# A transformer stack's turn in another order: mask matmul before the norm, first feed-forward turn rearranged

## What was changed

The mask matmul leaves `scores` and becomes a function `masks`, called in the turn before, in front of the norm's matmul, with its own wait for the bank's last reader. In stage 0, TensorE does the output projection straight behind the scores, the mean before the values projection and the variance at the turn's end, where it stood at the start of the next turn; ScalarE squares the deviations before it copies out the attention's result; VectorE adds the residual before it normalises the heads and centres before it rotates.

```diff
--- before.py
+++ after.py
@@ -1290,13 +1290,15 @@
                 last = mm(V_BANK[:, rows], Y[:, b, rows], wv[:, pair, :], start=True, stop=True)
             last.then_inc(v_done.sem, 1)
 
+        def masks(s, n):
+            if sub_done.any(s.turn, n):
+                pe.wait_ge(*sub_done.at(s.turn, n))
+            mm(SCORE_BANK, C["ident16"], C["mask16"], start=True, stop=False, skip_group_check=True)
+
         def scores(s, n):
             g, pair = n // 2, n % 2
             r = g % 2
             pe.wait_ge(*heads_in[r][pair].at(s.turn, HEADS_IN * (g // 2) + HEADS_IN))
-            if sub_done.any(s.turn, n):
-                pe.wait_ge(*sub_done.at(s.turn, n))
-            mm(SCORE_BANK, C["ident16"], C["mask16"], start=True, stop=False, skip_group_check=True)
             for odd in range(2):
                 for i in range(2):
                     for tile in range(4):
@@ -1376,10 +1378,10 @@
         def body(s):
             for t in s.range:
                 job, stage = s.stage(t)
-                if stage == 1:
-                    variance(s, job)
                 if t >= -1 and s.unit(t + 1):
                     scores(s, t + 1)
+                if stage == 0 and s.unit(t - 1):
+                    out_proj(s, t - 1)
                 if s.unit(t + 4):
                     project(s, t + 4)
                 if stage == 2:
@@ -1389,20 +1391,24 @@
                     up_value(s, t, job, 2)
                 if s.unit(t) and t >= 0:
                     turn_probs(s, t)
-                if t >= 0 and s.unit(t - 1):
+                if t >= 0 and stage != 0 and s.unit(t - 1):
                     out_proj(s, t - 1)
+                if stage == 0:
+                    mean(s, job)
                 if t >= -1 and s.unit(t + 1):
                     project_v(s, t + 1, job, stage)
+                if t >= -2 and s.unit(t + 2):
+                    masks(s, t + 2)
                 if s.unit(t + 4):
                     head_norm(s, t + 4)
-                if stage == 0:
-                    mean(s, job)
                 if stage in (1, 2):
                     up_gate(s, t, job, 0 if stage == 1 else 2)
                 if stage == 3:
                     down(s, job)
                 if s.unit(t) and t >= 0:
                     values(s, t)
+                if stage == 0:
+                    variance(s, job)
                 if stage == 1:
                     up_gate(s, t, job, 1)
 
@@ -1488,13 +1494,13 @@
                 if s.unit(t + 4):
                     logarithm(s, t + 4)
                     root(s, t + 4)
-                if t >= 0 and s.unit(t):
-                    copy_out(s, t)
                 if stage == 0:
                     ac.wait_ge(*centre_step.at(s.turn, 3 * job + 1))
                     if stat_done.any(s.turn, 2 * job):
                         ac.wait_ge(*stat_done.at(s.turn, 2 * job))
                     A(dsq[:], dx[:], ACT.Square).then_inc(rstd_step.sem, 1)
+                if t >= 0 and s.unit(t):
+                    copy_out(s, t)
                 if stage == 1:
                     ac.wait_ge(*ffn_in.at(s.turn, 80 * (job + 1) if job < 1 else 80))
                     gelu(s, job, 0)
@@ -1608,14 +1614,14 @@
                     if sum_done.any(s.turn, n - 1):
                         dv.wait_ge(*sum_done.at(s.turn, n - 1))
                     v.tensor_tensor(prob[:, r], bank, mx[:, r, :].unsqueeze(2).to_broadcast([P, 8, 64]), ALU.subtract).then_inc(sub_done.sem, 1)
+                if stage == 0:
+                    residual1(s, job)
                 if t >= -3 and s.unit(t + 3):
                     normalise_heads(s, t + 3)
                 if s.first and t + 5 < PARTS:
                     high_weights(s, t + 5, 0)
                 if t >= PARTS - 1 and t < 2 * PARTS - 1 and not s.last:
                     high_weights(s, t - PARTS + 1, 1)
-                if stage == 0:
-                    residual1(s, job)
                 if stage == 1:
                     scale_centred(s, job)
                 if stage == 2:
@@ -1623,6 +1629,8 @@
                     gated(s, job, 1)
                 if stage == 3:
                     gated(s, job, 2)
+                if stage == 0:
+                    centre(s, job)
                 if s.unit(t + 4):
                     rotate(s, t + 4)
                 if t >= -1 and s.unit(n):
@@ -1634,8 +1642,6 @@
                     if pn_done.any(s.turn, n - 1):
                         dv.wait_ge(*pn_done.at(s.turn, n - 1))
                     v.reciprocal(ri[:, r, :], rs[:, r, :]).then_inc(rec_done.sem, 1)
-                if stage == 0:
-                    centre(s, job)
                 if stage == 3:
                     residual2(s, job)
                 if s.resplit(job, stage):
```

## What the kernel has to compute

```python
def attn_layer(x, Wqkv, qs, ksc, Wo):          # 16 heads of 64, windows of 32 tokens
    q, k, v = heads(x @ Wqkv)
    q = rotary(l2norm(q) * qs, scale); k = rotary(l2norm(k) * ksc, 1 / scale)
    sim = einsum('bhwie,bhwje->bhwij', windows(q), own_and_previous_window(k)) * 8.0
    attn = softmax(where(mask, -max, sim))
    return merge(attn @ own_and_previous_window(v)) @ Wo

def ffn_layer(x, g, bln, W1, b1, W2, b2):      # hidden size 341
    mu = x.mean(-1); var = ((x - mu) ** 2).mean(-1)
    xn = (x - mu) / sqrt(var + 1e-05) * g + bln
    a, gate = split(xn @ W1 + b1)
    return a * gelu(gate) @ W2 + b2

for i in range(6):
    x = attn_layer(shift_tokens(x), ...) + x
    x = ffn_layer(shift_tokens(x), ...) + x
```

## Where the time went without the edit

| What | Before |
|---|---|
| Median of three runs | 1370.93 us (1365.84 to 1378.49) |
| Time of the profiled execution | 1366.57 us |
| Its span in the trace | 1363.8 us |
| TensorE matmuls busy | 1174.1 us, 86% |
| VectorE busy | 942.8 us, 69% |
| ScalarE busy | 838.3 us, 61% |
| GpSimd busy | 658.7 us, 48% |
| Granted TensorE clock, mean | 0.948 |

### Its profile

One profiled execution on the slowest core, in us unless ns is written; L12 is line 12 of the kernel. 1 busy time (PEld: TensorE's weight loads), 2 busy tenths in 40 slices (PEclk: granted clock), 3 DMA queues, 4 the chain that ended last, 5 costly groups with the idle time before them and its releaser, 6 DMA issues. The chain is left out here.

```text
span 1363.8 us, 26023 instructions
## 1 busy us (share of the span) xinstructions
PE 1174.1 (86%) x9636; PEld 726.5 (53%) x9636; DVE 942.8 (69%) x1207; ACT 838.3 (61%) x1260; POOL 658.7 (48%) x522
## 2 busy tenths in 40 slices
PE   7787869998557988898889989999888989999975
PEld 3222347786224655566555655656555655656551
DVE  2788957775736776776777767767776776767733
ACT  4553456664345668675776667775776767676744
POOL 1555524442326555645555555645555555555420
PEclk9887989999868999999999999999999999999997
DMA  3000035100203532444233432444233432434220
GB/s 106 1 0 0 1 48 193 46 24 1 92 14 87 134 96 68 111 114 108 69 96 98 124 94 74 109 116 112 69 96 96 122 98 74 106 92 108 73 58 16
DMA packets 75507, 107.08 MB, mean 79 GB/s; under 512 B 25347, under 2 KB 31938, under 8 KB 75002
## 3 DMA queue, kind: packets, MB, share of 16 engines
q1 hardware_dynamic: 75386, 105.47, 29.8%
HBM read 30.89 MB, written 0.59 MB: 23 GB/s over the span
## 5 line engine op out<-in xcount | busy, mean ns | idle before, releaser
L1667 POOL TENSOR_TENSOR st_sq_sum<-h 128x512 f32<-128x512 f32 x96 | 127.3, 1327 | 235.1 <-ACT h L1420 235.1
L1604 DVE TENSOR_REDUCE st_mx<-banks 128x8 f32<-128x512 f32 x96 | 66.4, 692 | 201.4 <-PE banks L1305 201.1
L1671 POOL TENSOR_TENSOR mo_w<-mo_w,x 128x512 f32<-128x512 f32 x96 | 122.1, 1272 | 160.1 <-DVE mo_w L1540 160.1
L1420 ACT ACTIVATE h<-banks 128x1024 f32<-128x1024 f32 x96 | 98.4, 1025 | 157.8 <-PE banks L1270 157.5
L1278 PE MATMUL banks<-st_sq_sum,head_ones 128*128 128x512 f32 x192 | 108.4, 647 | 41.5 <-POOL st_sq_sum L1667 41.5
L1290 PEld LDWEIGHTS banks<-st_wv,stream 128*128 128x128 f32 x768 | 102.3, 194 | 48.4 <-issue 47.8
L1539 DVE TENSOR_TENSOR x<-banks,st_scaled 128x1024 f32<-128x1024 f32 x96 | 117.0, 1219 | 14.3 <-ACT h L1420 12.8
L1550 DVE SCALAR_TENSOR_TENSOR st_turned<-st_rn,mo_w 128x1024 f32<-128x1024 f32 x96 | 120.9, 1259 | 5.4 <-ACT st_rn L1431 2.8
L1672 POOL TENSOR_TENSOR mo_w<-mo_w,x 128x512 f32<-128x512 f32 x96 | 122.2, 1272 | 0.0
L1329 PEld LDWEIGHTS banks<-st_p_blocks,st_vs 128*64 128x64 f32 x1536 | 77.8, 137 | 74.0 <-issue 72.6
L1540 DVE TENSOR_TENSOR mo_w<-banks,st_scaled 128x1024 f32<-128x1024 f32 x96 | 116.5, 1213 | 0.0
(11 more groups left out here) (230 smaller groups left out, 2656.1 us busy)
## 6 DMA issues: line engine op xcount, KB each, us to landing
st_qT<-st_turned SPq DMA_DIRECT2D x192, 128.0 KB, 2.4
st_k_blocks<-st_turned SPq DMA_DIRECT2D x384, 64.0 KB, 2.0
st_vs<-st_vn SPq DMA_DIRECT2D x96, 192.0 KB, 2.5
st_w_raw<-in_w_qk SPq DMA_DIRECT2D x12, 512.0 KB, 4.7
st_vs<-st_vn SPq DMA_DIRECT2D x96, 48.0 KB, 2.1
mo_w_all<-gate_rows SPq DMA_DIRECT2D x1, 3072.0 KB, 13.2
st_wv<-in_w_v SPq DMA_DIRECT2D x12, 256.0 KB, 3.0
st_wo<-in_wo SPq DMA_DIRECT2D x12, 256.0 KB, 3.1
```

The lines of the kernel that those rows point to most:

```text
L1667: nc.gpsimd.tensor_tensor(sq_sum[:], sq[:, 0, :], sq[:, 1, :], ALU.add).then_inc(sq_summed.sem, 1)
L1671: nc.gpsimd.tensor_tensor(cos_part[:, which, 0, :], cos_part[:, which, 0, :], sin_part[:, 1, :], ALU.subtract).then_inc(add_done.sem, 1)
```

## Measured

The edit saved 2.4% of the run time.

The change made the kernel faster: 1335.67 us (four runs, 1331.88 to 1337.89) against 1369.06 us (four runs), a ratio of 0.9758 with a 95% interval of 0.9727 to 0.9789. That is 33 us. Between the spans of the two profiled executions it is 31.5 us. 3.5 us of those lie ahead of the stack, in code that is the same (the first norm's matmul starts at 397.1 us instead of 400.6 us), so the stack itself took 28 us less. Over the eight traces of this document that start lies between 393.6 and 401.5 us, so a few us between two traces can come from code that nobody changed.

The account below looks back on a forecast made before the run. TensorE was taken as close to the limit, each turn a loop through other engines with the mask matmul in it. 1371 - 25 - 10 + 5 = 1341 us, range 1326 to 1360 us.

Parts of the forecast that it names:

- The mask: Mask matmul moved before the norm fills a 0.38 us wait there: 0.31 us in about 80 of 96 turns, 25 us.
- The variance's wait: First feed-forward turn: half of TensorE's 1.9 us wait for squared deviations stays; about 0.8 us in 12 turns, 10 us.
- The penalty for the keys' copies: VectorE's 1.41 us residual before the normalised heads starts keys' copies later; some slack may run out, costing 5 us.
- The strongest way to a slower kernel: Keys' copies set most turns, mask's gain becomes waiting, 1.41 us delay paid in 12 turns: 1388 us; slower over 1% 0.05.

## Looking back

### Why the prediction was right, and where its terms were off

The prediction was 1341 us, faster; measured were 1336 us, against 1369 us before. Direction and total were right. Of the three terms in its sum two missed, the third was right in size but not in its account of the turns, and the errors cancelled. Turns are counted here by their place in a layer's 16 (0 to 15); 0 and 8 are the first feed-forward turns of the two sequences.

**What caused the 33 us.** TensorE does the mask's matmul in the wait before the norm instead of at the start of the turn, and in the first feed-forward turns it waits for the squared deviations 1.0 us instead of 1.9 us. These are two parts of similar size, which add up within their intervals. Moving the mask matmul alone gave 17 us (ratio 0.9877, 0.9809 to 0.9945); the new order of the first feed-forward turn alone gave 14 us (0.9898, 0.9864 to 0.9932). Inside the second part, three moves were put back one at a time in the whole change: VectorE's centring behind the rotation again cost 10.5 us, its residual behind the normalised heads again 8 us, and ScalarE's square behind its copy again 7 us, the last not clear of noise (0.9809, 0.9745 to 0.9872, against 0.9758). Together that is more than 14 us, so these are not shares that add up. TensorE's own new order was never put back by itself, and what it brings alone is not shown.

**The mask, forecast 25 us, measured 17 us.** The step was that every turn in which TensorE waits for GpSimd's sum before the norm gains the mask's 0.31 us, 80 of 96 turns. That wait shows that the norm is started by another engine, not that its start follows the projection, and so not that the mask stands in the loop. Three places of 16 (turns 5, 6 and 7) became shorter by all that the mask takes (0.31 to 0.32 us), five more by 0.10 to 0.23 us. In turns 3 and 11, in which the down projection is done, ScalarE's table loads and gelu set when the square for the norm starts, and 0.31 us more went into the gap between projection and square (1.05 to 1.36 us); those turns kept their 11.17 us. With the mask alone moved, the median turns account for 6.5 us only, where the two traces differ by 14.3 us between turn 8 and the last scores. The rest lies in single turns off their median and is not explained by this step. That the move has to reach the norm's wait was right: with the mask left in its old turn, only ahead of the wait for the keys' copies, the kernel took 1362.2 us against 1366.5 us.

**The variance's wait, forecast to halve, 10 us.** TensorE's matmul for the variance waits for ScalarE's squared deviations. The step took a mean wait of 1.9 us, let half of it stay, and counted 0.8 us in each of twelve turns. The wait did fall to 1.0 us, and with the new order alone eleven of these turns became shorter by about 9.5 us together, and the kernel by 14 us, so the size was about right. But the mean hid two kinds of turn, and the step did not see what made the long ones. In four turns 8, a cast of weights on VectorE ahead of the residual took 1.36 instead of 0.29 us, and the centring stood behind everything else on VectorE's list; these turns took 12.35 us or more, and the wait 2.2 to 2.3 us. In the same place with a cast of 0.28 us the turn took 11.21 us and the wait 1.6 us. The new order took the deviations out from behind that list: 12.35 to 10.55 us there, against 11.23 to 10.56 us in turn 0. With only the centring put back, turn 8 took 12.31 us again.

**The penalty for the keys' copies, 5 us.** It was charged because VectorE's residual, 1.41 us, now stands ahead of the normalised heads, so that the keys' copies start later. It was not paid: apart from the stack's first turns, TensorE waited for keys only at the start of turns 5, 7, 13 and 15, before and after, and not in the turns behind the first feed-forward ones. The 7.5 us between the end of that residual and the scores were slack enough. Moving the residual back did not gain but cost time, 8 us by the ratios.

**How the total came out.** The mask was set 8 us too high, the penalty 5 us too high, and the rest of the new order brought some 4 us more than its 10. These errors nearly cancel: 30 us forecast, 31 us for the two parts measured alone, 33 us for the whole. That the total was so much closer than its terms is luck.

**The strongest way to a slower kernel**, keys' copies setting most turns, did not come: between 600 and 1300 us TensorE waited for them 15 times before and 15 times after, 12.2 and 15.0 us in total. With the mask gone from its head, the turn's first matmul is ready 0.31 us earlier, which is enough for the difference (15 x 0.31 = 4.7 us).

**What the prediction left out: the clock.** In the stack of the kernel before, its first scores and its last turns left out, nine stretches of 3.4 us were granted half the clock (1.2 instead of 2.4 GHz), after the change four; with the mask's move alone two, with the new order of the first feed-forward turn alone four. A stretch can cost at most 1.7 us, so five fewer are worth at most 8.5 us. The median turns account for 17.1 of the 25.0 us between turn 8 and the last scores (151.69 - 148.50 a layer, x 86 / 16), which leaves 7.9 us for turns off their median. Executions at equal mean clock agree: at 0.953 the kernel before took 1358.4 to 1362.6 us (three executions) and the kernel after 1331.9 and 1337.3 us, some 26 of the 33 us. So about three quarters of the gain is shorter turns at the same clock, and some 7 to 8 us, most likely, fewer falls of the clock. The last is argued from these counts; no run isolated it, and the mean clock of the kernel before alone varied from 0.939 to 0.953.

### What to carry to other kernels

A wait in front of an instruction shows room for work there, but work taken from elsewhere shortens the loop only if the loop runs through its old place: follow the releaser of the wait back round once for each kind of turn, not for one. An item that another engine's product hangs on belongs ahead of the bulk work in its engine's list, above all where that list holds an instruction whose duration varies with what a neighbour does. A new order can also bring such a collision about in a turn that had none; compare the durations of the same instruction before and after, not only the waits. Before a short, independent matmul is moved, look for the waits where the engine stands anyway.

### What the hardware showed

The cast of 128 x 256 float32 values on VectorE took 0.28 us undisturbed and up to 1.385 us. The slow ones run beside GpSimd's addition: 955.91 to 957.27 us against 955.85 to 957.12 us, so the cast ended 0.15 us after the addition. In the kernel before that holds for all 11 slow casts: the addition had started 0.03 to 0.11 us earlier, and the cast ended 0.15 us after it. Where the cast started up to 0.2 us ahead of the addition, or at most 0.01 us behind it, it took 0.28 to 0.29 us. The Trainium skill, "SBUF — State Buffer", section "Who interferes with whom", says that a cast can enter a mode that takes the port pair shared with GpSimd, and that whoever comes second is then blocked until the first is done. The order of the starts agrees; the cast ends 0.15 us behind the addition, though, which is less than the 0.28 us it takes alone.

The clock fell behind some waits. All nine stretches of the kernel before began 0.2 to 1.7 us after the end of a wait of TensorE of 1.7 to 2.3 us; of 23 waits over 1.3 us in that part, nine were followed by one. Four of the nine stood behind a 2.0 us gap ahead of the projection in turn 12, three behind a wait for the keys, two behind a wait for the squared deviations. After the change all four came with the gap in turn 12 (now 2.32 us), and none with the squared deviations. The windows view of the kernel before, for two of the nine stretches (window, busy us and instructions of the engines, granted clock, DMA share, GB/s):

```profile
core 0: us, PE busy (x) PEld busy (x) DVE busy (x) ACT busy (x) POOL busy (x), PEclk, DMA share, GB/s
791.90:795.30 3.40, 3.40 (x20) 2.33 (x13) 2.69 (x4) 0.00 (x0) 0.00 (x0) 0.52 0.33 92
...
1177.70:1181.10 3.40, 3.40 (x26) 2.54 (x19) 2.29 (x3) 0.00 (x0) 1.56 (x2) 0.53 0.31 87
```

TensorE shows as busy all through both, so the lower clock costs time here. What came ahead of the first of them is in the timeline of TensorE, as are the projection's matmuls in it, 0.63 us instead of 0.39 to 0.40 us:

```profile
790.81 0.39 PE L1299 MATMUL banks<-mask,ident 128*128 128x512 bf16 x1 [1.94 <-DMA st_k_blocks<-st_turned]
...
793.04 0.63 PE L1267 MATMUL banks<-st_y_high,st_w_low 128*128 128x512 f32 x1
793.47 0.63 PE L1270 MATMUL banks<-st_y_low,st_w_high 128*128 128x512 f32 x1
```

And a trace can lose the records of one instruction nearly whole: in five of the eight traces here 95 of 96 mask matmuls have none (the kernel after, and those with the mask moved alone, with the new order of the first feed-forward turn alone, with the mask ahead of the copies' wait and with the square put back), while those of the kernel before and of the kernels with the centring or the residual put back hold all 96. A wait read next to such a gap is too long by that matmul; a turn's length is not.
